# Four levels of early scatters in the last stage of a graph kernel, in place of two

### Which function is being tuned?

```python
def reference(x, src, dst, ...):
    edge_index = jnp.stack([src, dst])
    x = _layernorm(x + _L0_gnn_ref(x, edge_index, W_msg, b_msg, W_upd, b_upd))
    x = _layernorm(x + _L1_gnn_ref(x, edge_index, W, att_src, att_dst))
    return x
# _L0: messages (x[src], x[dst]) @ W_msg + b, summed by dst; (x, sum) @ W_upd + b
# _L1: attention with a self loop on every node; softmax by dst, sum of h[src] * (e + 1)
```

### What does the change do?

There are four levels in place of two: 111 partitions from step 0, 114 from step 8, 116 from step 16 and 121 from step 29. Late rows are 2176 (17 tiles of 128), not 2688 (21 tiles); the loads of late rows are 5, not 6. The early scatters remain 196 instructions. Two more stores of `late_idx` are issued in stage A, and two more counts are read and waited for in stage D, since both loop over the levels.

```diff
-EARLY_FROM = ((0, 110), (28, 120))
-LATE_N = 2688
+EARLY_FROM = ((0, 111), (8, 114), (16, 116), (29, 121))
+LATE_N = 2176
```

### What did one profiled run look like?

How to read it: one execution, slowest core, us unless ns; L and a number is a source line. 1 busy time by engine, 2 the same in 40 slices (tenths; PEclk the granted TensorE clock), 3 DMA queues, 4 the chain that set the end, 5 groups by cost and what they waited for, 6 DMA issues and landing times.

```text
span 1588.3 us, 24692 instructions
## 1 busy us (share of the span) xinstructions
PE 1139.9 (72%) x6615; PEld 896.2 (56%) x6666; DVE 958.9 (60%) x3619; ACT 814.2 (51%) x3392; POOL 796.3 (50%) x830
## 2 busy tenths in 40 slices
PE   1777888887787878861167777877777898878860
PEld 1767777777777777750055665655654454544430
DVE  5346666667777777840055565555578677766660
ACT  0334454454566666640055665665686566646650
POOL 4655555554666566347733323324302556565566
PEclk9989999999999999985578988888897989989975
DMA  2345555444666666641145555545464777767741
GB/s 63 88 119 143 139 153 145 139 137 125 204 195 205 197 210 204 188 145 27 24 120 152 165 152 154 163 151 163 142 198 149 232 228 233 235 201 223 220 132 50
DMA packets 191332, 250.64 MB, mean 158 GB/s; under 512 B 29424, under 2 KB 100087, under 8 KB 191195
## 3 DMA queue, kind: packets, MB, share of 16 engines
q1 hardware_dynamic: 163515, 209.96, 42.1%
q0 software_dynamic: 27680, 39.11, 10.7%
HBM read 144.16 MB, written 117.78 MB: 165 GB/s over the span
## 4 chain that ended last, share of the span: by engine, by line
PE 27%; DVE 21%; issue 18%; ACT 16%; another core or an unknown queue 15%; POOL 3%; DMA 0%; SPq 0%; DVEq 0%; ACTq 0%; POOLq 0%
PE bank L856 9%; ACT squares L1092 7%; PE bank L842 3%; ACT squares_e L1092 3%; DVE x_t L1411 3%; ACT rows L1246 2%; DVE delta L1572 2%; DVE out_st L1432 2%; ACT root_z L1107 2%; PE bank L864 2%; DVE rows L1445 2%; PE bank L881 2%; DVE bank L1500 2%; DVE s_z L1427 1%
## 5 line engine op out<-in xcount | busy, mean ns | idle before, releaser
L856 PE MATMUL bank<-w_yz,x_t 128*128 128x256 f32 x1568 | 448.3, 418 | 82.9 <-DVE x_t L1411 32.6
L1092 ACT ACTIVATE squares<-bank 128x256 bf16<-128x256 f32 (+1 forms) x784 | 291.6, 379 | 283.0 <-remote 144.0
L856 PEld LDWEIGHTS bank<-w_yz,x_t 128*128 128x128 f32 x1568 | 296.3, 210 | 151.1 <-issue 58.9
L748 POOL DMA_INDIRECT rows<-h_rows,q_i x196 | 196.1, 1001 | 289.2 <-DVE q_i L1514 198.6
L783 POOL DMA_INDIRECT out<-rows,dst_inner x196 | 197.3, 1007 | 142.1 <-ACT rows L1246 75.6
L705 POOL DMA_INDIRECT ring<-in_x,src_i x196 | 186.3, 950 | 147.1 <-PE bank L864 83.3
L705 POOL DMA_INDIRECT ring<-in_x,heads_all x196 | 188.9, 964 | 130.0 <-PE bank L864 83.2
L842 PE MATMUL bank<-ident,x_in 128*128 128x128 f32 (+1 forms) x784 | 127.6, 288 | 173.3 <-DVE x_t L1411 123.9
L1427 DVE RECIPROCAL s_z<-root_z 128x2 f32<-128x2 f32 x382 | 62.3, 163 | 314.0 <-issue 170.8
L842 PEld LDWEIGHTS bank<-ident,x_in 128*128 128x128 f32 (+1 forms) x784 | 96.2, 149 | 223.4 <-issue 219.5
L1432 DVE TENSOR_TENSOR out_st<-bank,s_z 128x256 f32<-128x256 f32 x382 | 162.2, 425 | 13.2
(11 more groups left out here) (310 smaller groups left out, 2207.4 us busy)
## 6 DMA issues: line engine op xcount, KB each, us to landing
x_in<-in_x SPq DMA_DIRECT2D x195, 256.0 KB
out<-out_st SPq DMA_DIRECT2D x195, 256.0 KB
src_rows<-delta SPq DMA_DIRECT2D x49, 264.0 KB
rows<-src_rows SPq DMA_DIRECT2D x49, 264.0 KB
h_rows<-delta SPq DMA_DIRECT2D x49, 264.0 KB
node_rows<-node SPq DMA_DIRECT2D x49, 256.0 KB
ring<-node_rows SPq DMA_DIRECT2D x49, 256.0 KB
sum_rows<-rows SPq DMA_DIRECT2D x49, 256.0 KB
```

What stands on the lines that cost most here:

```text
L748: pool.indirect_dma_start(rows[:, t, :], None, h_rows.rearrange("p (t c) -> (p t) c", c=HA), bass.IndirectOffsetOnAxis(ap=q_i[:, t:t + 1], ...
L856: pe.matmul(bank[0:parts, b, j * 256:j * 256 + 256], x_t[:, k % 2, r:r + parts], w_yz[:, :], start=j == 0, stop=True, skip_group_check=True)
L1092: return nc.scalar.activation(squares_to, in_, ACT.Square, scale=float(D) ** -0.5, accum_out=out1)
```

### How fast was the old version?

| | |
|---|---|
| measured time, median of 3 runs | 1227.23 us (1226.22 to 1227.34) |
| span of the profiled execution | 1588.3 us |
| GpSimd busy in the span | 796.3 us, 50% |
| early scatters | 196, mean 1007 ns |
| late scatters | 21, median 978 ns |
| first and last start of an early scatter | 1217.2 us and 1555.0 us |
| first and last start of a late scatter | 1556.3 us and 1582.0 us |

### What was expected?

GpSimd bounds the kernel's tail, its 21 late scatters following without a wait. Removing 4 at 1.287 us gives 5.1 us, or 4.0 us if scaled; taking 4.7 us, it predicted 1222.5 us, between 1220.9 and 1224.9 us.

### Faster or slower?

New time over old: 1.0262, so slower.

The kernel became slower: 1259.28 us (median of 5 runs, 1258.9 to 1261.42) against 1227.34 us (1226.22 to 1228.65), a ratio of 1.0262 with a 95% interval of 1.0250 to 1.0275. That is 31.9 us more, where 4.7 us less was forecast.

The account below looks back on a forecast made before the run.

Parts of the forecast that it names:

- early scatters of 110 to 120 partitions and late ones of 128: GpSimd's scatters: the cost is the engine's, about 1 us for each of these sizes alike.
- the added rows should be free: Early scatters: still 196 instructions with a few more partitions each, at no added cost.
- four late scatters less: GpSimd's tail: 4 of 21 late scatters removed at 1.287 us each, 5.1 us saved in the profile's time.
- the scale of the measured time: Tail saving: profiled span is 1.29 times measured time; if that stretch applies, 4.0 us is left; 4.7 us taken.
- GpSimd waits 75.6 us for ScalarE's rows in the last stage: Last stage: GpSimd waited for ScalarE's rows 21 times, 75.6 us in all.
- a short stall is caught up before the end: Mid-stage: stalls from added count reads and dense-store waits at steps 8 and 16 are made up.
- the strongest way to a slower kernel: Eager levels wait for dense stores, GpSimd carries say 8 us into the tail, ending about 1230.5 us; slower: chance 0.04.

### Why was the prediction wrong?

The main cause: a scatter's time on GpSimd goes by its number of partitions divided by the largest divisor up to 16 of that number (here called the quotient), and the new counts have large quotients. From step 0 to step 27 the change put 111 (3 x 37), 114 (6 x 19) and 116 (4 x 29) in place of 110 (11 x 10), so quotients of 37, 19 and 29 in place of 10; the scatters took 1.35, 1.12 and 1.26 us in place of 0.99 us. With the four levels and everything else of the change kept, and only the counts set to 110, 112, 112 and 120, the kernel took 1230.06 us, not 1259.28 us. With only 111 in place of 110 for 28 steps of the kernel before it took 1275.74 us, not 1227.7 us. Why GpSimd's time follows the quotient is not shown by these runs; that it does is.

- The prediction took early scatters of 110 to 120 partitions and late ones of 128 to cost about 1 us alike, so that the added rows should be free. This is the step that failed. The three counts of the trace, 110, 120 and 128 (0.99, 1.00 and 0.98 us), all have a large divisor (11, 15 and 16), so their like durations said nothing of 111. In a run with 24 counts a scatter took from 0.91 us (64) to 2.37 us (113), 0.866 us plus 0.0132 us times the quotient, within 0.03 us. With the change's counts the 196 early scatters kept GpSimd busy 30.3 us longer (226.8 against 196.5 us).
- It took four late scatters less to be worth 5.1 us, perhaps 4.0 us on the scale of the measured time, and went on with 4.7 us. The first number was right: from the first late scatter to the last scatter of all it is 27.0 us in both profiles of before and 21.9 us after. Scaling it by the ratio of span to measured time was wrong: in the profile of before whose span is 1224.4 us a late scatter again comes every 1.29 us.
- It read that GpSimd waits 75.6 us for ScalarE's rows in the last stage, so that a short stall is caught up before the end. This failed too. The profile that was read had a span of 1588.3 us where the measured time is 1227 us; in the one of 1224.4 us these waits are 19.2 us, mostly early in the stage, and GpSimd finishes its early scatters 16.5 us after ScalarE has made the last row. So little could be given back: shorter waits for rows returned 7.8 us (11.4 us after the change), while idle time in which GpSimd waited for nothing that the profile shows grew by 12.5 us, and the stretch from the first early scatter to the first late one became 35.8 us longer.
- That the more eager levels wait for dense stores was named as the strongest way to a slower kernel. The time came out slower, but not by this: the scatters waited 0.3 us for dense stores, and the levels after the first 0.1 us, as little as with the four levels and small quotients, where GpSimd was not late. In a kernel with six levels, whose level of 120 partitions begins at step 24 and not at 28, such a wait cost 12.8 us that nothing gave back, so the mechanism exists.

What stays open is the last 8 us of the run with the four levels and other counts, 1230 us and not the 1222 us that cheap scatters should give: its trace shows the first early scatter 3.0 us later and 6.1 us more from the start of the last scatter to the end. The later start also came with two levels and other counts (2.5 and 2.8 us), so it does not need the four levels. Whether the change's own idea, fewer late tiles, can make this kernel faster was not shown by a run: with 17 late tiles and small quotients it was 2.4 us slower than the kernel before with four levels and a few rows left out, and 8.0 us slower with six.

### What carries over to other kernels?

Choose the number of partitions of an indirect DMA for its divisors, not for its size: in this kernel's scatters, one row of 512 bytes per partition, 112 or 117 partitions cost about as much as 96, and 113 more than twice that. Where a few rows more or less do not matter, round the count to one that has a divisor near 16. When equal durations in a trace are to vouch for a new size, ask what the sizes seen have in common. And where a profile's span is far from the measured time, its idle times are no slack to build on; look for the engine that finishes last behind its producer.

### What did the runs show of the hardware that was not expected?

- The step from 112 to 113 partitions takes an indirect scatter from 0.95 to 2.37 us on GpSimd.
- A large quotient costs more than the scatter's own time: with 111 partitions GpSimd paused for 4.1 to 4.8 us after every 26th scatter, four times in 112 scatters, and with 110 it paused once as long in the whole stage. No run here shows what makes the pauses.
- From the start of the last scatter to the end of the program it took 5.0 us in the kernel before, 6.7 us after the change, 11.0 us with four levels and other counts, 5.1 us with 111 partitions, and 4.6 us with six levels. The last data landed about 2.3 us after that scatter's issue in the run of 11.0 us as in that of 5.0 us. No run here shows what sets the rest.
- GpSimd's queue moved 32,608 packets after the change, not 27,680, for 39.26 MB against 39.11 MB. With 111 in place of 110 partitions in 112 scatters of the kernel before it was 33,056, which is 48 more for each of these scatters (5,376 over 112).
